# Four more tables of a recommendation tower looked up by one-hot products in place of gathers

## The diff under test

The gathers of one of the seven columns of fields (`EXTRA_J`, four tables of 1250 rows) are left out, 16 of 112. Those four tables are loaded whole in 10 pieces of 125 rows each, and looked up as the four others are, so that there are 72 pieces in place of 32. The loaded tables go into a ring of three buffers, a load waiting until the table three before it has been used. The ids of the four fields are first reordered by DMAs of single elements into `ids_x` in DRAM. The gathered rows have buffers for nine groups, a group has three units of two columns for three banks, the copies of looked-up rows are all on ScalarE, and the products of a group are issued in two halves.

```diff
+GATHERED_ROWS = (1250, 12500, 1000, 1000, 1250, 1250, 12500, 1250, 1000, 1000, 12500, 12500, 1000, 12500,
+                 12500, 1000, 1250, 12500, 1250, 12500, 1250, 1000, 1000, 1250, 1250, 1000, 1250, 1250)
+EXTRA_J = 5
...
-    UNITS = [tuple(range(j, min(j + 2, GPF))) for j in range(0, GPF, 2)]
+    JS = [j for j in range(GPF) if j != EXTRA_J]
+    UNITS = [JS[n:n + 2] for n in range(0, len(JS), 2)]
     UPG = len(UNITS)
     BANKS = 3
-    ACT_UNITS, DVE_UNITS = (0, 2), (1, 3)
+    ACT_UNITS, DVE_UNITS = (0,), (1, 2)
     ACT_PARTS, DVE_PARTS = len(ACT_UNITS) + 1, len(DVE_UNITS)
-    ROW_GROUPS = 6
-    LOADS = (4, 2, 2, 2)
+    ROW_GROUPS = 9
+    EXTRA = range(EXTRA_J * FPG, EXTRA_J * FPG + FPG)
+    LOOKUPS = SMALL + FPG
+    PIECES = [VC] * SMALL + [GATHERED_ROWS[f] // VP for f in EXTRA]
+    FIRST = [sum(PIECES[:k]) for k in range(LOOKUPS + 1)]
+    TABLES, IDS = 3, 4
+    LOADS = (4,) + (2,) * (LOOKUPS - 1)
...
+        def looked_part(g):
+
+            return e[:, g % 2, :, :].rearrange("p k (b r f) -> p (k b) r f", r=FPG, f=2 * FPG)[:, :, 2:, FPG:]
+
+        def looked_rows_of(g):
+            return looked_up[:, g, :, :, :].rearrange("p k b (r f) -> p (k b) r f", f=FPG)
+
+        def looked_of(k, kd):
+
+            return looked_up[:, :, kd, :, k - SMALL if k >= SMALL else FPG + k]
+
+        def table_rows(k, p0, p1, v0, v1):
+
+            if k < SMALL:
+                return small_tables[k, p0:p1, v0:v1, :]
+            base = table_bases(GATHERED_ROWS)[EXTRA[k - SMALL]]
+            whole = tables[base:base + VP * PIECES[k], :].rearrange("(p v) d -> p v d", v=PIECES[k])
+            return whole[p0:p1, v0:v1, :]
...
-            for k in range(SMALL):
-                sp.dma_start(ids_all[:, k, :], ids_small[k:k + 1, :].broadcast_to([P, BATCH])
-                             ).then_inc(small_ids_in[k], 16)
-                sp.dma_start(small_sb[VE:, k, :, :], small_tables[k, VE:, :, :]).then_inc(small_rest_in[k], 16)
+            for k in range(LOOKUPS):
+                if k >= TABLES:
+                    sp.wait_ge(small_used, FIRST[k - TABLES + 1])
+                if k < SMALL:
+                    its_ids = ids_small[k:k + 1, :]
+                else:
+                    sp.wait_ge(ids_x_in, 16 * FPG)
+                    its_ids = ids_x[k - SMALL:k - SMALL + 1, :]
+                sp.dma_start(ids_all[:, k % IDS, :], its_ids.broadcast_to([P, BATCH])).then_inc(small_ids_in[k], 16)
+                slot = k % TABLES
+                sp.dma_start(small_sb[VE:, slot, 0:PIECES[k], :], table_rows(k, VE, VP, 0, PIECES[k])
+                             ).then_inc(small_rest_in[k], 16)
                 for n in range(LOADS[k]):
-                    pieces = slice(n * (VC // LOADS[k]), (n + 1) * (VC // LOADS[k]))
-                    sp.dma_start(small_sb[0:VE, k, pieces, :], small_tables[k, 0:VE, pieces, :]
+                    v0, v1 = (m * PIECES[k] // LOADS[k] for m in (n, n + 1))
+                    sp.dma_start(small_sb[0:VE, slot, v0:v1, :], table_rows(k, 0, VE, v0, v1)
                                  ).then_inc(small_in[k][n], 16)
                 if k == 0:
                     sp.dma_start(dense_sb[:, :], dense_t).then_inc(dense_in, 16)
+                if k == 1:
+                    for f in range(FPG):
+                        sp.dma_start(ids_x[f:f + 1, :].rearrange("o (g b) -> o g b", b=QUAD),
+                                     ids[f * QUAD:(f + 1) * QUAD, :, EXTRA_J:EXTRA_J + 1].rearrange("b g o -> o g b"),
+                                     allow_slow_non_contiguous=True).then_inc(ids_x_in, 16)
...
-                for j in range(GPF):
-                    pool.indirect_dma_start(rows[:, g % ROW_GROUPS, j, :], None, tables,
+                for n, j in enumerate(JS):
+                    pool.indirect_dma_start(rows[:, g % ROW_GROUPS, n, :], None, tables,
                                             bass.IndirectOffsetOnAxis(idx[:, g, j:j + 1], 0)
-                                            ).then_inc(row_in[g % ROW_GROUPS][j], 16)
+                                            ).then_inc(row_in[g % ROW_GROUPS][n], 16)
 
...
-                for n, j in enumerate(UNITS[i]):
-                    pe.wait_ge(row_in[g % ROW_GROUPS][j], 16 * (g // ROW_GROUPS + 1))
+                for n in range(2):
+                    pe.wait_ge(row_in[g % ROW_GROUPS][2 * i + n], 16 * (g // ROW_GROUPS + 1))
                     for kd in range(KD):
                         last = nc.tensor.transpose(turned[:, u % BANKS, kd, n * P:(n + 1) * P],
-                                                   rows[:, g % ROW_GROUPS, j, kd * P:(kd + 1) * P], ident[:, :])
+                                                   rows[:, g % ROW_GROUPS, 2 * i + n, kd * P:(kd + 1) * P],
+                                                   ident[:, :])
                 last.then_inc(turned_ready, 1)
 
-            def multiply(g):
-                pe.wait_ge(parts_act, (g + 1) * ACT_PARTS)
-                pe.wait_ge(parts_dve, (g + 1) * DVE_PARTS)
+            def multiply(g, q):
+                if q == 0:
+                    pe.wait_ge(parts_act, (g + 1) * ACT_PARTS)
+                    pe.wait_ge(parts_dve, (g + 1) * DVE_PARTS)
                 if g >= 2:
-                    pe.wait_ge(sums_act, g - 1)
-                    pe.wait_ge(sums_dve, g - 1)
-                for q in range(QPG):
-                    for t in range(TPQ):
-                        for kd in range(KD):
-                            for n in range(FPG):
-                                row = (q * TPQ + t) * FPG + n
-                                its = e[:, g % 2, kd, row * F:(row + 1) * F]
-                                last = nc.tensor.matmul(gram[QUAD * n:QUAD * (n + 1), g % 2, q, t, 0:F], its, its,
-                                                        start=(kd == 0), stop=(kd == KD - 1))
-                    last.then_inc(quads_multiplied, 1)
+                    pe.wait_ge((sums_act, sums_dve)[q], g - 1)
+                for t in range(TPQ):
+                    for kd in range(KD):
+                        for n in range(FPG):
+                            row = (q * TPQ + t) * FPG + n
+                            its = e[:, g % 2, kd, row * F:(row + 1) * F]
+                            last = nc.tensor.matmul(gram[QUAD * n:QUAD * (n + 1), g % 2, q, t, 0:F], its, its,
+                                                    start=(kd == 0), stop=(kd == KD - 1))
+                last.then_inc(quads_multiplied, 1)
...
+            pe.wait_ge(looked, LOOKUPS * KD)
             for g in range(GROUPS):
                 done = g // GPC - 1
-                for i in range(BANKS):
-                    turn(g, i)
+                turn(g, 0)
+                turn(g, 1)
                 if done >= 0 and g % GPC == 3:
                     third_layer(done)
                 if g:
-                    multiply(g - 1)
+                    multiply(g - 1, 0)
                 if done >= 0 and g % GPC == 1:
                     pack(done)
                 if done >= 0 and g % GPC == 2:
                     second_layer(done)
-                turn(g, BANKS)
+                turn(g, 2)
+                if g:
+                    multiply(g - 1, 1)
                 if done >= 0 and g % GPC == 1:
                     first_layer(done)
-            multiply(GROUPS - 1)
+            for q in range(QPG):
+                multiply(GROUPS - 1, q)
...
+            def copy_looked(k, kd):
+                act.wait_ge(small_used, FIRST[k + 1])
+                copy(looked_of(k, kd), lookup_columns(k, kd)).then_inc(looked, 1)
...
+                row_of = small_rows_sb if PIECES[k] == VC else more_rows_sb
...
+                                            row_of[:, v:v + 1], None, ALU.is_equal)
...
+            more = max(PIECES)
+            nc.vector.tensor_scalar(quarter_sb[:, :], small_rows_sb[:, 0:1], (more - VC) / VC, None, ALU.mult
+                                    ).then_inc(rows_made, 1)
+            dve.wait_ge(rows_made, 1)
+            nc.vector.tensor_scalar(more_rows_sb[:, 0:VC], small_rows_sb[:, :], quarter_sb[:, :], None, ALU.add
+                                    ).then_inc(rows_made, 1)
+            dve.wait_ge(rows_made, 2)
+            nc.vector.tensor_scalar(more_rows_sb[:, VC:], more_rows_sb[:, 0:more - VC], float(VC), None, ALU.add
+                                    ).then_inc(rows_made, 1)
+            dve.wait_ge(rows_made, 3)
```

More of the change, by code:

```diff
@@ L60, in dlrm_tower @@
     assert D == 2 * P and F == QUAD and H1 == 4 * P and ND == HALF
-    assert UPG == 4 and QUAD == QPG * TPQ * FPG
+    assert UPG == BANKS and QUAD == QPG * TPQ * FPG and len(GATHERED_ROWS) == FPG * GPF
+    assert sum(GATHERED_ROWS) == tables.shape[0] and all(GATHERED_ROWS[f] % VP == 0 for f in EXTRA)
+    assert EXTRA_J % 2 == 1 and SMALL == FPG
     with ExitStack() as ctx:
@@ L75, in dlrm_tower @@
         idx = sb("idx", [P, GROUPS, GPF], I32)
```

(100 more changed lines are left out.)

## The program it belongs to

```python
e = jnp.stack([tbl_0[ids[:, 0]], ..., tbl_31[ids[:, 31]]], axis=1)      # 512 x 32 x 256
dots = jnp.einsum('bnd,bmd->bnm', e, e)
z = dots[:, iu, ju]                                                      # pairs i < j
h = jnp.concatenate([z, dense_ctx], axis=1)                              # 512 x 512
h = jnp.maximum(h @ W_top1 + b_top1, 0.0)                                # 512 x 512
h = jnp.maximum(h @ W_top2 + b_top2, 0.0)                                # 512 x 256
y = h @ W_top3
```

## The kernel as it stood

| what | us |
|---|---|
| median of 3 runs | 170.38 (169.93 to 171.7) |
| profiled execution, its time | 168.89 |
| its span | 166.7 |
| PE (TensorE matmuls) busy | 134.9 (81% of the span) |
| POOL (GpSimd) busy, 112 gathers | 110.0, 0.98 each |
| DVE (VectorE) busy | 61.4 |
| ACT (ScalarE) busy | 57.3 |

### One profiled run, no edit

The page is one execution under the profiler, slowest core; times in us unless marked ns, Lnnn a source line. Parts: engine busy times, 40 slices in busy tenths (PEclk is TensorE's granted clock), DMA queues, the critical chain, the costliest instruction groups (busy, mean ns, idle before and its releaser), DMA issues.

```text
span 166.7 us, 6011 instructions
## 1 busy us (share of the span) xinstructions
PE 134.9 (81%) x2674; PEld 113.3 (68%) x2674; DVE 61.4 (37%) x134; ACT 57.3 (34%) x132; POOL 110.2 (66%) x116
## 2 busy tenths in 40 slices
PE   7699999999698579499976469998477669996594
PEld 7678776777576378298965158996355449885593
DVE  1195888894542134311322601122105210223511
ACT  3141917270754235106443121345122210651010
POOL 0777777778777777777777777777777777730000
PEclk9959999999999978969999855999655558999999
DMA  4999999989764333333343333333333343330000
GB/s 81 255 222 260 260 262 236 277 208 242 175 193 128 101 110 115 99 105 121 96 109 119 94 111 117 94 110 116 96 110 114 97 111 114 97 99 4 4 0 0
DMA packets 9669, 21.95 MB, mean 132 GB/s; under 512 B 3208, under 2 KB 3848, under 8 KB 9593
## 3 DMA queue, kind: packets, MB, share of 16 engines
q0 software_dynamic: 5376, 14.69, 31.7%
q1 hardware_dynamic: 3851, 6.82, 17.0%
q10 hardware_dynamic: 418, 0.07, 0.3%
HBM read 21.56 MB, written 0.00 MB: 129 GB/s over the span
## 4 chain that ended last, share of the span: by engine, by line
POOL 41%; PE 22%; issue 16%; DMA 12%; SPq 3%; ACT 1%; DVE 1%; POOLq 1%; DVEq 0%
POOL rows L268 41%; DMA small_sb<-small_tables 11%; PE gram L282 9%; PE gram L315 4%; PE turned L299 3%; PE gram L394 2%; DMA rows<-tables,idx 2%; PE turned L382 1%; SPq L240 1%; PE turned L401 1%; SPq L235 1%; SPq L237 1%; POOLq L63 1%; ACT looked_up L413 1%; DVE e L544 1%
## 5 line engine op out<-in xcount | busy, mean ns | idle before, releaser
L268 POOL DMA_INDIRECT rows<-tables,idx x112 | 110.0, 982 | 37.3 <-issue 33.2
L299 PE MATMUL turned<-ident,rows 128*128 128x128 f32 x224 | 36.4, 307 | 10.9 <-DMA rows<-tables,idx 4.6
L315 PE MATMUL gram<-e 128*32 128x32 f32 x2048 | 30.3, 210 | 12.6 <-issue 12.0
L299 PEld LDWEIGHTS turned<-ident,rows 128*128 128x128 f32 x224 | 27.4, 154 | 16.3 <-DMA rows<-tables,idx 5.6
L315 PEld LDWEIGHTS gram<-e 128*32 128x32 f32 x2048 | 25.7, 120 | 18.3 <-issue 16.6
L544 DVE COPY e<-turned 128x512 f32<-128x512 f32 (+1 forms) x32 | 17.7, 556 | 34.6 <-PE turned L299 34.4
L413 ACT ACTIVATE e<-turned 128x512 f32<-128x512 f32 x32 | 18.8, 601 | 22.0 <-PE turned L299 21.9
L550 DVE COPY sums<-gram 128x128 f32<-128x128 f32 x16 | 6.2, 386 | 47.8 <-PE gram L315 47.8
L282 PE MATMUL gram<-one_hot,small_hi 125*128 125x512 f32 x64 | 21.4, 416 | 2.3 <-DVE small_lo L530 2.3
L282 PE MATMUL gram<-one_hot,small_lo 125*128 125x512 f32 x64 | 20.7, 406 | 0.0
L413 ACT ACTIVATE small_hi<-small_sb 125x256 fp32r<-125x256 f32 x32 | 11.4, 409 | 18.8 <-DMA small_sb<-small_tables 15.7
(11 more groups left out here) (46 smaller groups left out, 69.6 us busy)
## 6 DMA issues: line engine op xcount, KB each, us to landing
small_sb<-small_tables SPq DMA_DIRECT2D x6, 448.0 KB, 19.4
rows<-tables,idx POOLq DMA_INDIRECT x112, 2.8
ids_all<-ids_small SPq DMA_DIRECT2D x4, 256.0 KB, 12.2
small_sb<-small_tables SPq DMA_DIRECT2D x4, 224.0 KB, 6.2
w_sb<-w SPq DMA_DIRECT2D x1, 512.0 KB
w_sb<-w_pairs SPq DMA_DIRECT2D x9, 48.0 KB
small_sb<-small_tables SPq DMA_DIRECT2D x4, 104.0 KB
w_sb<-w_pairs SPq DMA_DIRECT2D x11, 16.0 KB
```

What stands on the lines that cost most here:

```text
L268: pool.indirect_dma_start(rows[:, g % ROW_GROUPS, j, :], None, tables, bass.IndirectOffsetOnAxis(idx[:, g, j:j + 1], 0)).then_inc(row_in[g ...
L299: last = nc.tensor.transpose(turned[:, u % BANKS, kd, n * P:(n + 1) * P], rows[:, g % ROW_GROUPS, j, kd * P:(kd + 1) * P], ident[:, :])
L315: last = nc.tensor.matmul(gram[QUAD * n:QUAD * (n + 1), g % 2, q, t, 0:F], its, its, start=(kd == 0), stop=(kd == KD - 1))
```

## Measured

Slower: a run takes 14.5% more time than it did.

The new kernel takes 194.81 us (median of 4, 194.46 to 197.78), against 170.2 us before: a ratio of 1.145, 95% interval 1.138 to 1.152. The profiled execution took 194.49 us with a span of 192.7 us.

What follows compares the result with a forecast made beforehand. TensorE was to set the pace: 85 us until the groups start, 64 for groups, 21 for layers, 13 for the tail, 183 us of span; with 2 to 3 us more, 186 us, 8 times in 10 between 176 and 198.

Steps and rivals of the forecast that it cites:

- the groups start: After the lookups and both halves of the last copy on ScalarE (2.2 us), TensorE's groups begin at about 85 us.
- groups and layers: TensorE's work after the lookups: 16 groups at 4 us, 64 us, and three chunks of layers, 21 us.
- the tail: The stretch behind the last products to the end, 13.2 us before, entered in the sum as 13 us.
- The end moves from GpSimd's gathers to TensorE: With 96 gathers for 112, GpSimd's chain is 20 us shorter and off the path; TensorE sets the pace.
- Forty more pieces at 0.97 us, 39 us: In TensorE's lookups, four tables of ten pieces, 0.97 us a piece, add 39 us before the first group.
- Lookups ending at 81 to 86 us: Lookups, ended at 41.7 us before, end at 81, or 86 if ring, larger loads or ids_x elements delay a table.
- those 5 us: In the lookups, the span from 81 to 86 us, for a table delayed by ring, larger loads or ids_x elements.
- the row buffers for nine groups as a help: GpSimd can gather on during the lookups; nine groups are gathered by about 85 us, and it stays ahead.
- Groups at 4 us, layers at 7 us a chunk: On TensorE, a group takes 3.3 us bare, 4 with gaps, 64 for 16; three chunks of layers take 21.
- The way to end faster, 165 us: Groups at 2.9 us, products 1.3, lookups finishing at 81 us; chance 0.07 for faster by over 1%.

## Afterwards

### Why the prediction was right, and where its sum was off

The prediction was slower, 186 us with 176 to 198; measured 194.8. Its mechanism held, and one term of its sum was too small. Its span was to be 183 us and is 192.7: the groups start 15.2 us later than forecast (100.25 for 85), groups and layers take 4 us less (81.05 for 85) and the tail 1.6 us less (11.4 for 13). That the total still lies in the range is partly luck: with groups and tail as forecast it would have been about 200 us.

**The end moves from GpSimd's gathers to TensorE: right.** Before, the gathers set the end; after, no gather is on the chain of waits. The span grows by 26.0 us, and that is three parts: the groups start 57.3 us later (100.25 against 42.94), groups and layers take 29.5 us less (81.05 against 110.56), the tail 1.8 us less. When the groups begin so late their rows are there (TensorE has no wait for a gather in them), so they run at TensorE's pace and no longer at that of the gathers. That gives back about half of what the lookups add. The forecast did not say how: TensorE's granted clock in the groups rose from 0.83 to 1.00 and its matmuls were busy 69.9 us in place of 87.4, about 4 us of that for the transposes that are gone; the other 12 us are less idle time.

**Forty more pieces at 0.97 us, 39 us: about right.** The last table's ten pieces took 9.42 us, 0.94 each. With the ids of the added fields handed in ready by the host and the gathers begun later, so that the loads were always ahead, 72 pieces took 62.6 us, 0.87 each.

**Lookups ending at 81 to 86 us, with up to 5 us for the ring, the larger loads and the 2,048 single elements: wrong in size.** They ended at 98.2 us. This is the term that was mis-sized, and the elements are its cause. When the host handed the four rows of ids in ready and nothing else changed, the kernel took 174.3 us, 20.5 less, and in the profiled execution the lookups ended at 80.15 us, 18.05 us sooner. Issued twice, the elements cost another 18.8 us of lookups and the kernel took 213.3 us. The same bytes copied along the same way as four rows of 2 KB left the lookups' end at 81.0 us. From 16 to 32 us, while the elements were under way and just behind them, the DMA engines moved 33 to 115 GB/s in place of about 260, so TensorE waited 8.3 us for the third table's pieces, and the clock granted to TensorE was 0.50 from 32 to 40 us (1.00 in the same stretch with the ids handed in ready). Issued on ScalarE's queue in place of SyncE's, they left the kernel at 192.6 us, no faster beyond the noise.

Of the 90.1 us from the first lookup matmul at 8.09 us to the end, 72 pieces at 0.91 us (the pace within a table at full clock) are 65.5, the waits for pieces 18.5, and the remaining 6 us are, by the timeline, mostly pairs of matmuls at 1.05 us in place of 0.62 behind those waits.

**The loads beside the gathers: not in the prediction, except as part of those 5 us.** It counted the row buffers for nine groups as a help, since GpSimd can run on through the lookups. But gathers and table loads share the DMA engines. With buffers for six groups, nothing else changed, the gathers stopped at about 50 us, the lookups ended at 92.8 us and the kernel took 190.5 us, 4.3 less, although gathers set the end again. With the ids handed in ready, holding the first gather back until two tables were used, from 4 to 24 us, brought the lookups' end from 80.15 to 71.0 us and the time from 174.3 to 167.4 us. In the kernel as changed, leaving out the low-part matmuls, half of TensorE's lookup work, brought the end of the lookups only from 98.2 to 93.9 us, while TensorE's waits for pieces grew from 19.2 to 33.2 us: there the loads, and the elements in front of them, set the pace and not TensorE.

**Groups at 4 us, layers at 7 us a chunk, 85 us in all: close.** It was 81.05 us. Products at full clock took about 1.5 us per group, and the gaps marked "issue" in front of them 6.4 us in all, where 10.8 had been seen before. The tail was 11.4 us for 13.2.

**The way to end faster, 165 us: not what this kernel does, but within reach.** The forecast named it as the strongest way to be wrong; it asked for a group at 2.9 us and lookups ending at 81 us. With the ids handed in ready, the gathers held back and one wait of TensorE less, the kernel took 166.1 us, 0.981 of before (0.976 to 0.985), by the lookups' end at 70.6 us rather than by faster groups. So four tables in place of 16 gathers can gain about 2% here, once the single elements are gone and the gathers give way to the table loads; as made, the change costs 14.5%.

What stays open is why the elements slow everything beside them, and why the rate stayed at 65 to 115 GB/s from 20 to 32 us, when most of the small packets had already gone by (1,172 packets under 512 bytes from 16 to 20 us, 24 from 24 to 28). SyncE needed 8.65 us to issue one DMA in that stretch, but that reads as effect and not as cause: with the elements on ScalarE's queue SyncE was held up nearly as long, 8.10 us for two loads, and the gathers, which GpSimd went on issuing every 1.25 us, moved 0.11 MB from 24 to 32 us, against 0.80 MB with the ids handed in ready. What grew is the time that a packet takes, by the records of the queue that loads the tables (packets, MB, share of the 16 engines), from 24 to 28 us in the kernel as changed and from 24 to 32 us with the ids handed in ready:

```profile
q1 hardware_dynamic: 95, 0.20, 72.2%
...
q1 hardware_dynamic: 435, 1.29, 62.3%
```

That is an estimate of 0.49 us for a packet in the first (0.722 x 16 x 4 us / 95) and 0.18 us in the second.

### What to carry to other kernels

A small reordering done by DMA can cost by the pieces it falls into and not by its bytes: 8 KB in 2,048 elements cost 18 us here, and in four rows of 2 KB about 1 us. Hand such data in ordered, and count the pieces of every new DMA before its bytes. When lookups are loaded beside gathers, look at who needs the DMA engines first: a later start for the stream that has slack was worth 7 us, and smaller row buffers, which only stop the gathers for a while, 4.3 us.

### What the runs showed of the hardware that was not expected

- 2,048 elements of four bytes, DRAM to DRAM, took from the lookups 18.05 us, and a second set 18.8 us more. By the packets' records that is not time of their own: where they ran on ScalarE's queue, its 2,475 packets from 2 to 22 us took 13.5% of the 16 engines, an estimate of 17 ns each (0.135 x 16 x 20 us / 2,475), while other packets took longer than without them. The Trainium skill, "DMA: Bandwidth & Descriptors", section "Why small descriptors are slow (HBM only)", says that transfers in small pieces pay a fixed overhead for every piece. This case agrees that the pieces cost and not the bytes; the slowing of the other packets shows only in these runs.
- They slow transfers on every queue, the gathers' too: from 16 to 20 us all queues together moved 33 GB/s, against 248 with the ids handed in ready.
- Around a wait of 8.3 us TensorE's granted clock stood at 0.50 (1.2 GHz), and pairs of lookup matmuls behind it took 1.05 us in place of 0.62, so that a late load costs more than the wait for it.
